# An attention block over 16 images: split weights reloaded as raw weights and split again on the engines, y freed by chunks, one eviction moved

### Which function is being tuned?

```python
x = normal((16, 512, 32, 32), float32)         # b, c, h, w; 4 heads of 128
mean, var = x.mean((1, 2, 3)), x.var((1, 2, 3))  # per image
y = (x - mean) / sqrt(var + 1e-5) * gn_weight + gn_bias
y = y.reshape(b, 512, 1024).transpose(0, 2, 1)
q, k, v = split(y @ qkv_w.T + qkv_b, 3)        # then 4 heads of 128
attn = softmax(q @ k.T / sqrt(128))            # 1024 x 1024 per head
o = attn @ v
o = (o.reshape(b, 1024, 512) @ out_w.T + out_b).transpose(0, 2, 1)
return x + o.reshape(b, c, h, w)
```

### What was edited?

The DRAM copy now holds the raw weights (one 768 KB piece per head, copied from DRAM to DRAM at the start) and not the split pair. A reload brings 768 KB into the slot's low half; ScalarE then writes the high half (keys and values, then queries with the scale), GpSimd turns the raw keys and values in place into their low half, and VectorE those of the queries. These splits stand in the even steps: ScalarE's between the second high part of `turned` and the first projection, GpSimd's after the last low part, VectorE's at the end of the step. The reloads are issued once the scores of the step are done, ahead of the store of the step's squares and no longer behind it. The four loads of the next image's x stand together in step 1. In step 4 the last two projections of values run chunk by chunk of y side by side, and each chunk is freed when both have used it. VectorE evicts the step's first projection before it waits for the earlier squares to be stored and before its first transpose. In the opening two of four heads are split, not all four.

```diff
+        sp_turn = sem("sp_turn")
+        y_used = sem("y_used")
+        blocks_flat = blocks[:, :, :, :].rearrange("p g c n -> p (g c n)")
+        staged = [blocks_flat[:, 0:PIECE], blocks_flat[:, PIECE:2 * PIECE],
                   rows[:, :, :].rearrange("p m n -> p (m n)")]
+        wo_pair = [w[:, :, :].rearrange("p h n -> p (h n)") for w in (wo_hi, wo_lo)]
+        KEY_VALUE, QUERIES = slice(QUERY, PIECE), slice(0, QUERY)
+
+        def raw_weights(k):
+            return staged[k] if k < 2 else w_now[:, k % 2, 1, :].bitcast(F32)
...
         def _(sp):
             for c in range(CC):
                 sp.dma_start(x_in[:, c, :], x[0, c * P:(c + 1) * P, :]).then_inc(x_loaded[c], DMA_DONE)
-            for i in range(HEADS):
+            for i in range(2):
                 sp.dma_start(staged[i], w_qkv[:, i, :]).then_inc(stage_loaded[i], DMA_DONE)
-            sp.dma_start(staged[HEADS], w_out).then_inc(stage_loaded[HEADS], DMA_DONE)
-
-            for h in (0, 1):
-                sp.wait_ge(weight_split_dve, h + 1)
-            sp.wait_ge(weight_split_dve, len(DVE_PIECES))
...
-            sp.wait_ge(weight_split_pool, len(POOL_PIECES))
+            sp.dma_start(staged[2], w_out).then_inc(stage_loaded[2], DMA_DONE)
+            for h in range(HEADS):
+                sp.dma_start(w_raw[h], w_qkv[:, h, :]).then_inc(w_saved, DMA_DONE)
+
+            sp.wait_ge(wo_ready, 1)
             for m in range(CC):
                 sp.dma_start(rows[:, m, :], x_of(0, m, 0)).then_inc(rows_loaded[m], DMA_DONE)
...
             save_blocks(0)
+            def load_weights(h, free_at):
+                sp.wait_ge(ring_ready, free_at)
+                sp.dma_start(w_now[:, h % 2, 1, :].bitcast(F32), w_raw[h % HEADS]).then_inc(w_loaded[h % 2], DMA_DONE)
+
+            sp.wait_ge(w_saved, HEADS * DMA_DONE)
+            load_weights(2, FIRST.count(("q", 0, 1)))
             for n in (1, 2):
                 sp.wait_ge(blocks_ready, TILES * (n + 1))
                 save_blocks(n)
-            sp.wait_ge(w_saved, 4 * DMA_DONE)
-            sp.wait_ge(w_loaded[0], DMA_DONE)
-            sp.wait_ge(w_loaded[1], DMA_DONE)
-
-            def load_weights(h, free_at):
-                sp.wait_ge(ring_ready, free_at)
-                sp.dma_start(w_now[:, h % 2, :, :].rearrange("p a n -> p (a n)").bitcast(F32),
-                             w_split[h % HEADS].rearrange("p a n -> p (a n)").bitcast(F32)
-                             ).then_inc(w_loaded[h % 2], DMA_DONE)
 
...
-
-                if not last:
-                    sp.wait_ge(y_ready, CC * (b + 1))
-                    load_x(0)
-                    load_x(1)
 
...
                     if n + AHEAD < UNITS or not last:
-                        sp.wait_ge(blocks_ready, TILES * UNITS * b + TILES * (n + AHEAD + 1))
-                        save_blocks(n + AHEAD)
-                    if n == 1 and not last:
-                        load_x(2)
-                        load_x(3)
+                        sp.wait_ge(scores_ready, TILES * UNITS * b + TILES * (n + AHEAD + 1))
+                        sp.sem_inc(sp_turn, 1)
                     if n == 1:
                         load_weights(3, place.count(("vt", 1, 1)))
+                    if n == 1 and not last:
+                        sp.wait_ge(y_ready, CC * (b + 1))
+                        for c in range(CC):
+                            load_x(c)
                     if n in (3, 5) and not last:
                         load_weights((n + 5) // 2, place.count(("vt", (n + 1) // 2, 1)))
                     if n == 7 and not last:
                         load_weights(2, place.count(("vt", NEXT, 1)))
+                    if n + AHEAD < UNITS or not last:
+                        sp.wait_ge(blocks_ready, TILES * UNITS * b + TILES * (n + AHEAD + 1))
+                        save_blocks(n + AHEAD)
                 for m in range(CC):
                     store(m, 1)
                 if not last:
                     for m in range(CC):
                         load_rows(m, 1)
 
-            load_weights(2, START_N)
             with sp.Fori(0, BATCHES - 1) as b:
                 batch(b, False)
             batch(BATCHES - 1, True)
...
+            def low_weights(b, h):
+                pool.wait_ge(weight_hi, 2 * (HEADS * b + h) + 1)
+                pool.sem_inc(pool_turn, 1)
+                hi, lo, raw = w_now[:, h % 2, 0, :], w_now[:, h % 2, 1, :], raw_weights(h)
+                pool.tensor_tensor(lo[:, KEY_VALUE], raw[:, KEY_VALUE], hi[:, KEY_VALUE].bitcast(F32),
+                                   ALU.subtract).then_inc(weight_split, 1)
+
...
-            for i in POOL_PIECES:
-                pool.wait_ge(weight_hi, hi_written(i))
-                pool.tensor_tensor(pieces[i][1], staged[i], pieces[i][0].bitcast(F32),
-                                   ALU.subtract).then_inc(weight_split_pool, 1)
+            pool.wait_ge(wo_hi_ready, 1)
+            pool.tensor_tensor(wo_pair[1], staged[2], wo_pair[0].bitcast(F32), ALU.subtract).then_inc(wo_ready, 1)
             for unit in (0, 1):
                 for t in range(TILES):
                     scale(unit, t)
+            low_weights(0, 2)
...
+                    if s == 2 or s % 2 == 0 and not last:
+                        low_weights(b, s // 2 + 2)
...
-            def weights(i):
-                act.wait_ge(stage_loaded[i], DMA_DONE)
-                hi = pieces[i][0]
-                if i == HEADS:
-                    act.activation(hi, staged[i], ACT.Copy).then_inc(weight_hi, 1)
-                    return
-                act.activation(staged[i][:, 0:QUERY], staged[i][:, 0:QUERY], ACT.Copy,
-                               scale=SCALE).then_inc(weight_scaled, 1)
-                act.activation(hi[:, QUERY:PIECE], staged[i][:, QUERY:PIECE], ACT.Copy).then_inc(weight_hi, 1)
-                act.wait_ge(weight_scaled, i + 1)
-                act.activation(hi[:, 0:QUERY], staged[i][:, 0:QUERY], ACT.Copy).then_inc(weight_hi, 1)
+            def split_weights(k):
+
+                hi, raw = w_now[:, k % 2, 0, :], raw_weights(k)
+                act.activation(hi[:, KEY_VALUE], raw[:, KEY_VALUE], ACT.Copy).then_inc(weight_hi, 1)
+                act.activation(hi[:, QUERIES], raw[:, QUERIES], ACT.Copy, scale=SCALE).then_inc(weight_hi, 1)
+
+            def split_loaded(b, h):
+                act.wait_ge(w_loaded[h % 2], DMA_DONE * (2 * b + h // 2))
+                split_weights(h)
...
-            weights(0)
-            weights(1)
+            act.wait_ge(stage_loaded[0], DMA_DONE)
+            split_weights(0)
             for c in range(CC):
                 y_part(0, c)
-            for i in range(2, HEADS + 1):
-                weights(i)
+            act.wait_ge(stage_loaded[1], DMA_DONE)
+            split_weights(1)
+            act.wait_ge(stage_loaded[2], DMA_DONE)
+            act.activation(wo_pair[0], staged[2], ACT.Copy).then_inc(wo_hi_ready, 1)
             act.wait_ge(q_bias_scaled, 1)
             for result in (("k", 0, 0), ("k", 0, 1), ("q", 0, 0)):
                 high(FIRST, result)
-            act.wait_ge(weight_split_dve, len(DVE_PIECES))
-            act.wait_ge(weight_split_pool, 1)
             for t in range(TILES):
                 exponential(0, t, transposed=False)
...
             for result in FIRST_RESULTS[-5:]:
                 high(FIRST, result)
+            split_loaded(0, 2)
...
+                    if s == 2 or s % 2 == 0 and not last:
+                        split_loaded(b, s // 2 + 2)
                     if split:
                         high(place, split.pop(0))
                     if attends:
...
@@ -558,8 +551,13 @@
                     for result in split:
                         high(place, result)
                     if s == 4 and not last:
-                        act.wait_ge(ring_ready, place.count(("vt", 3, 1)))
                         for c in range(CC):
+                            if c < CC - 1:
+                                act.wait_ge(y_used, (CC - 1) * b + c + 1)
+                                act.sem_inc(act_turn, 1)
+                            else:
+                                act.wait_ge(ring_ready, place.count(("vt", 3, 1)))
+                                act.sem_inc(act_turn, 1)
                             y_part(b + 1, c)
...
-            def weights(i):
-                dve.wait_ge(weight_hi, hi_written(i))
-                dve.tensor_tensor(pieces[i][1], staged[i], pieces[i][0].bitcast(F32),
-                                  ALU.subtract).then_inc(weight_split_dve, 1)
+            def low_keys_values(h):
+                dve.wait_ge(weight_hi, 2 * h + 1)
+                hi, lo, raw = w_now[:, h % 2, 0, :], w_now[:, h % 2, 1, :], raw_weights(h)
+                dve.tensor_tensor(lo[:, KEY_VALUE], raw[:, KEY_VALUE], hi[:, KEY_VALUE].bitcast(F32),
+                                  ALU.subtract).then_inc(weight_split, 1)
+
+            def low_queries(b, h):
```

(81 more changed lines are left out.)

### What did one profiled run look like?

The page is one execution under the profiler, slowest core; times in us unless marked ns, Lnnn a source line. Parts: engine busy times, 40 slices in busy tenths (PEclk is TensorE's granted clock), DMA queues, the critical chain, the costliest instruction groups (busy, mean ns, idle before and its releaser), DMA issues.

```text
span 3156.8 us, 40264 instructions
## 1 busy us (share of the span) xinstructions
PE 2947.6 (93%) x12864; PEld 2388.4 (76%) x12864; DVE 2015.6 (64%) x2581; ACT 1472.3 (47%) x2126; POOL 1902.5 (60%) x1130
## 2 busy tenths in 40 slices
PE   5899899898999999999999999989989999998996
PEld 4678787787877878878777777878778787787875
DVE  6575766657666575766657667576665756666562
ACT  4354544535445454544535445444454544535352
POOL 4565656656666475665657557565665756646564
PEclk9899999999999999999999999999999999999998
DMA  6768767677777767868677686776777778686765
GB/s 235 236 208 247 254 216 257 224 233 256 227 259 228 247 217 246 282 194 276 210 235 269 214 281 212 244 256 224 248 238 238 235 237 268 208 278 204 240 227 171
DMA packets 265782, 747.99 MB, mean 237 GB/s; under 512 B 18720, under 2 KB 18720, under 8 KB 257312
## 3 DMA queue, kind: packets, MB, share of 16 engines
q1 hardware_dynamic: 130320, 477.16, 48.2%
q10 hardware_dynamic: 135312, 268.46, 24.9%
HBM read 437.27 MB, written 308.28 MB: 236 GB/s over the span
## 4 chain that ended last, share of the span: by engine, by line
PE 54%; DMA 23%; issue 8%; DVE 6%; POOL 5%; ACT 2%; SPq 1%; ACTq 1%; DVEq 0%; POOLq 0%
PE ring L770 27%; DMA turned<-squares_dram 20%; PE attended L770 13%; PE bank L770 13%; POOL turned L397 4%; DVE y_lo L607 2%; DVE neg_max L612 1%; DMA squares_dram<-blocks 1%; DVE blocks L620 1%; ACT turned_hi L482 1%; DMA out_dram<-rows 1%; DVE bn L579 1%; POOL probs L391 1%; SPq L293 1%; ACT y_hi L461 1%
## 5 line engine op out<-in xcount | busy, mean ns | idle before, releaser
L397 POOL TENSOR_TENSOR turned<-turned,turned_hi 128x1024 fp32r<-128x1024 f32 x512 | 1229.8, 2431 | 107.7 <-ACT turned_hi L482 106.8
L391 POOL TENSOR_SCALAR probs<-probs,row_scale 128x1024 f32<-128x1024 f32 x512 | 576.6, 1128 | 1101.0 <-DVE row_scale L616 1100.5
L476 ACT ACTIVATE probs<-bank,neg_max 128x1024 f32<-128x1024 f32 x512 | 572.3, 1118 | 1081.5 <-DVE neg_max L612 1053.4
L770 PE MATMUL ring<-y_hi,w_now 128*128 128x512 f32 x3072 | 974.7, 392 | 19.3 <-DVE y_lo L607 9.1
L612 DVE TENSOR_REDUCE neg_max<-bank 128x1 f32<-128x1024 f32 x512 | 609.8, 1216 | 202.5 <-PE bank L770 191.7
L770 PEld LDWEIGHTS ring<-y_hi,w_now 128*128 128x128 f32 x3072 | 580.4, 189 | 146.0 <-issue 14.8
L482 ACT ACTIVATE turned_hi<-turned 128x1024 fp32r<-128x1024 f32 x512 | 519.7, 1052 | 360.3 <-DMA turned<-squares_dram 360.2
L620 DVE STREAM_TRANSPOSE blocks<-probs 128x1024 f32<-128x1024 f32 x512 | 632.2, 1236 | 77.7 <-DMA squares_dram<-blocks 65.1
L770 PE MATMUL ring<-y_lo,w_now 128*128 128x512 f32 x1536 | 600.2, 391 | 0.0
L770 PE MATMUL bank<-k_hi,q_hi 128*128 128x512 f32 x1024 | 422.8, 413 | 85.4 <-ACT probs L476 72.5
L770 PE MATMUL attended<-turned_hi,v_hi 128*128 128x512 f32 x1024 | 414.4, 405 | 85.4 <-POOL turned L397 84.9
(11 more groups left out here) (57 smaller groups left out, 2602.7 us busy)
## 6 DMA issues: line engine op xcount, KB each, us to landing
squares_dram<-blocks SPq DMA_DIRECT2D x512, 512.0 KB, 8.1
turned<-squares_dram ACTq DMA_DIRECT2D x256, 1024.0 KB, 10.2
w_now<-w_split_dram SPq DMA_DIRECT2D x62, 1536.0 KB, 13.2
x_in<-x_dram SPq DMA_DIRECT2D x64, 512.0 KB, 8.0
rows<-x_dram SPq DMA_DIRECT2D x128, 256.0 KB, 5.6
out_dram<-rows SPq DMA_DIRECT2D x128, 256.0 KB, 8.9
w_split_dram<-w_now SPq DMA_DIRECT2D x2, 1536.0 KB, 8.9
blocks<-w_qkv_dram SPq DMA_DIRECT2D x2, 768.0 KB, 8.2
```

What stands on the lines that cost most here:

```text
L391: pool.tensor_scalar(probs[:, t, :], probs[:, t, :], row_scale[:, t:t + 1], 1.0, ALU.mult, ALU.mult).then_inc(probs_ready, 1)
L397: pool.tensor_tensor(turned[:, :, pair, :], turned[:, :, pair, :].bitcast(F32), turned_hi[:, :, pair, :].bitcast(F32), ALU.subtract).then_ ...
L476: act.activation(probs[:, t, :], scores_of(t), ACT.Exp, bias=neg_max[:, t:t + 1], accum_out=row_sum[:, t:t + 1]).then_inc(exp_ready, 1)
L770: done = nc.tensor.matmul(psum, left, right, start=(m == 0), stop=(m == final))
```

### What were the times without the change?

| | |
|---|---|
| median of 3 runs | 3174.81 us (3170.0 to 3185.31) |
| the profiled execution: its time, its span | 3158.57 us, 3156.8 us |
| TensorE busy | 2947.6 us, 93% |
| VectorE busy | 2015.6 us, 64% |
| ScalarE busy | 1472.3 us, 47% |
| GpSimd busy | 1902.5 us, 60% |
| DMA moved | 747.99 MB, mean 237 GB/s |
| weight reloads | 62 of 1536 KB, median 13.2 us to landing |
| granted TensorE clock, whole span | 0.979 of full speed |
| the same from 1522 to 1552 us (step 4 of one image) | 0.84 |

### Faster or slower?

New time over old: 1.0407, so slower.

The kernel takes 3306.80 us (median of three, 3298.81 to 3311.99) against 3174.81: a ratio of 1.0407 (ratios are taken of the means of the runs), 95% interval 1.0353 to 1.0460. It is slower, far outside the forecast range. The profiled execution took 3311.99 us, its span is 3310.2 us.

What follows compares the result with a forecast made beforehand. TensorE was taken to bound the image loop, busy 2947.6 of 3156.8 us. From 3174.8, less 35 (loop) and 10 (opening), plus 10 for added GpSimd splits, gives about 3140 us, range 3090 to 3185.

Steps and rivals of the forecast that it cites:

- a small deduction: Step 4: VectorE evicts before four transposes, behind a ScalarE split of some 1.6 us, so not all 4 to 5 us comes through.
- its gain there: Step 4: VectorE reaches y at about 1540.0 instead of 1541.2, worth 1 to 2 us per image.
- The gain on the transfers: Step 4: with the reload halved and issued early, the turned squares should land some 4 to 5 us sooner.
- the way to the slow side: Mid-step reloads and x loads hit the squares' second half, GpSimd's scales late: 3 us in four steps per image, about 3205; slower 0.17.
- The expected 35 + 10 us: Loop: 2 to 3 us in each of 15 images, some 35 us; opening: fewer weight splits and no saved-weights wait, 10 us.
- the two waits of the forecast: TensorE in the image loop: 84.9 us for GpSimd's low halves and 72.5 us for exponentials, almost all its idle time.

### Why was the prediction wrong?

The forecast was 3140 us and faster; the kernel took 3306.80 us, 4.07% slower (interval 3.53 to 4.60%).

The profiled executions show where. The table has the time per image from the last reciprocal of a step to that of the next, in us (means of the 13 or 14 middle images; step 8 is the last of an image):

| kernel | 1 | 2 | 3 | 4 | 5 | 6 | 7 | 8 | sum |
|---|---|---|---|---|---|---|---|---|---|
| before | 20.6 | 20.3 | 21.4 | 28.3 | 20.6 | 19.9 | 31.2 | 30.2 | 192.6 |
| after | 22.4 | 24.2 | 21.1 | 30.5 | 20.5 | 19.8 | 35.1 | 29.7 | 203.3 |
| after, both orders undone | 22.3 | 20.4 | 21.8 | 30.3 | 20.5 | 19.1 | 32.7 | 29.7 | 196.7 |
| the same, low weight splits left out | 23.3 | 19.2 | 24.2 | 27.1 | 20.5 | 18.9 | 32.8 | 29.7 | 195.7 |
| the same, SyncE's issues as before | 21.0 | 24.0 | 20.8 | 27.3 | 20.5 | 19.0 | 31.2 | 29.8 | 193.6 |

- **The main cause, which the forecast had as a small deduction.** VectorE and ScalarE work in fixed orders, and the change put a wait into VectorE's: it evicts a step's first projection ahead of its transposes, and in even steps ScalarE makes the high half of it only behind the new weight split. With these two orders undone, and everything else of the change kept, the kernel took 3212.38 us, ratio 1.0141: 2.66 of the 4.07 hundredths, some 84 us. In the trace VectorE waits 191.7 us for q's high half (50.4 before) and 187.1 us for k's (104.3), the maxima come late, and TensorE's wait for exponentials rises from 72.5 to 187.4 us. Undoing them gives back 3.8 us per image in step 2 and 2.5 in step 7, and only 0.2 in step 4.
- **The step that failed.** The forecast priced the new orders in step 4 alone, as a deduction from its gain there (VectorE still reaching y 1.2 us earlier), and put them at nothing in every other step. In step 2 the same orders made the maxima 3.6 us later (10.75 to 14.34 us after the last reciprocal), and TensorE waits 3.36 us for exponentials there, where it had waited only for GpSimd (0.26 and 0.71 us).
- **Step 4 failed too, and one image hid it.** In the image that the forecast worked from, VectorE reached y 12.54 us after the step's last reciprocal; in the image shown after, it was 11.45, the gain that was forecast. But over 15 images it was 11.02 us before and 12.85 after: the image of the forecast was the second slowest. The start of the next maxima moved from 18.3 to 20.6 us after the reciprocal. With the orders undone it is 20.2; with the new orders kept and the low weight splits left out it is 17.9. So what loses in step 4 is the splits and not the orders, and without the splits the gain on the transfers shows.
- **The added splits: right count, wrong price.** The forecast took 2431 ns for each GpSimd split and charged 10 us in all, as GpSimd mostly idles there. The splits took 2882 ns, and what they cost is time of VectorE: in step 4 y_lo, which reads two SBUF operands, takes 9.08 us for four beside GpSimd's operations and 4.86 us when GpSimd is idle. Leaving out GpSimd's and VectorE's low splits gained 0.94 hundredths (30 us) with the old orders and 1.32 (42 us) with the new.
- **Why one order alone gave little.** With only the eviction put back the kernel took 3285.06 us, with only ScalarE's split put back 3295.66; neither gain is clear of the noise. In step 2 each cut VectorE's idle time for q's high half, from 3.8 to 2.1 and 2.3 us, but its own query split then fell beside GpSimd's operations and grew from 1.1 to 2.1 and 2.4 us. With both undone the two are 1.0 and 1.4 us. The eviction order alone, put into the kernel before, cost 67 us (3239.75 against 3172.71), but behind steps 1, 6 and 8: it shows that the order can cost much by itself, not how the 84 us divide.
- **The gain on the transfers: right in its mechanism, eaten by its place.** The median reload fell from 13.2 to 6.4 us, and the turned squares of step 4 landed 11.6 us after their issue and not 16.07, as forecast (4 to 5 us sooner). The forecast named the collision of the mid-step issues with the other half of the squares as the way to the slow side, and gave it too little: with both orders undone and the low splits left out the kernel stood at 1.0047, and with SyncE's order of issues put back as well at 0.9978. So the new order of issues costs 0.69 hundredths, 22 us. It shows in step 7: ScalarE waits 5.4 us per image there for the turned squares in the kernel after, 1.8 in the kernel before, and 2.5 with SyncE's order put back. How much of that is the reload, the x loads or the later store of the squares was not tried.
- **The expected 35 + 10 us.** What is left of the change without these parts (a reload of half the bytes, y freed by chunks, ScalarE's split behind q, the shorter opening) is worth 0.22 hundredths, 7 us (ratio 0.9978, 0.9959 to 0.9997), and not 45. By the traces it is the opening's, and the loop has none of it: one image takes 193.6 us against 192.6, and the stretch up to the end of the ninth unit's exponentials 222.1 against 228.9. TensorE's wait for GpSimd's low halves is 101.0 us there, more than the 84.9 before. That the two waits of the forecast were almost all of TensorE's idle time was generous as well: 157.4 of 209.2 us.

The four terms add up to the result, 2.66 + 0.94 + 0.69 - 0.22 = 4.07 hundredths, because each is the difference of one run to the next, and each is uncertain by about 0.2 to 0.65 hundredths either way, by the intervals of its two runs. They depend on the order in which they are taken (the orders are worth 2.28, 1.0275 less 1.0047, once the splits are out).

Part of the first term is the clock: the busy time of TensorE rose by 51 us for the same matmuls (2947.6 to 2998.7) as the mean granted clock fell from 0.979 to 0.957, and with both orders undone it is 0.975. Before, it was 0.90 in the mean behind step 4 and 0.99 or more behind every other step; after, it is 0.95 behind step 7, 0.91 behind step 2 and 0.87 behind step 4, where TensorE's waits lie. One such stretch, behind the wait of 7.42 us for exponentials (the column behind POOL's is the granted clock):

```profile
core 0: us, PE busy (x) PEld busy (x) DVE busy (x) ACT busy (x) POOL busy (x), PEclk, DMA share, GB/s
1822.80:1825.50 2.70, 2.70 (x6) 2.15 (x7) 1.00 (x3) 1.57 (x3) 2.23 (x2) 0.50 0.48 149
```

TensorE is busy through it at a granted clock of 0.50, which is 1.2 GHz. The Trainium skill, "TensorE: Matmul & The Clock Gate", Part 1, says that the gate halves the clock of 2.4 GHz when TensorE was idle; the trace agrees, with 0.50 behind 7.42 us of idle time.

### What carries over to other kernels?

Where engines work in fixed orders, price a moved instruction in every step of the loop and not only in the worst one, and in the mean of many rounds and not in one: ask in each what it waits for, and what that had ready to do meanwhile. A waiting instruction belongs behind work that is ready, and new work of its producer belongs behind what the consumer waits for; undo such a pair together before judging either. And count a GpSimd operation on SBUF as time of VectorE too, where VectorE has an operation with two SBUF operands beside it.

### What did the runs show of the hardware?

VectorE's operations that read two operands from SBUF are held up beside GpSimd's. The query split of 512 columns took 1.05 us at best and 6.89 us when it began just after GpSimd's first of three operations in a row: it was not let in between them. y_lo took 4.86 us for four alone, 7.20 and 9.08 us beside GpSimd, and then GpSimd's own operations grew as well (3.34 us for a split and not 2.42). VectorE's q_lo, which takes one of its two operands from PSUM, kept its mean of 0.73 to 0.74 us in every run. The Trainium skill, "SBUF — State Buffer", section "SBUF: two separate sides", has this rule: VectorE and GpSimd share one pair of SBUF ports, a VectorE operation with two SBUF inputs and a GpSimd operation that reads SBUF exclude one another, and the one that starts second is fully blocked. The runs agree with it, with 6.89 us against 1.05 beside them, and here the blocked one was passed over more than once.
